# Banded attention with 32-row score pieces and a longer distance between its two score products

### Which function is being tuned?

```python
def _L1_attn_ref(x, Wq, bq, Wk, bk, Wv, bv, Wo, bo):
    EMBED_DIM, NUM_HEADS, WINDOW = 128, 16, 128
    B, S, E = x.shape
    H, D, W = NUM_HEADS, EMBED_DIM // NUM_HEADS, WINDOW
    scale = jnp.sqrt(jnp.asarray(D, x.dtype))
    q, k, v = heads(x @ Wq + bq), heads(x @ Wk + bk), heads(x @ Wv + bv)
    offs = jnp.arange(-W, W + 1)
    idx = jnp.arange(S)[:, None] + offs[None, :]
    valid = (idx >= 0) & (idx < S)
    idxc = jnp.clip(idx, 0, S - 1)
    k_win, v_win = k[:, :, idxc, :], v[:, :, idxc, :]
    scores = jnp.einsum('bhsd,bhswd->bhsw', q, k_win) / scale
    scores = jnp.where(valid[None, None], scores, -jnp.inf)
    attn = jax.nn.softmax(scores, axis=-1)
    out = jnp.einsum('bhsw,bhswd->bhsd', attn, v_win)
    return out.transpose(0, 2, 1, 3).reshape(B, S, E) @ Wo + bo
```

### What does the change do?

Each score product and each turned product is split into four, by 32 of its output partitions. A piece is multiplied only with the 288 columns that the band of its 32 positions can reach (fewer at the ends of a batch entry), and is written to its own 32 partitions of the same PSUM bank; the columns outside are not written. The four pieces count as one on the semaphore. In the order of TensorE the turned products run two heads further on: two of them come ahead of the alternating part, which then pairs scores of head h with the turned product of head h-2, and two are left for the end. On ScalarE the copies of the value products and of the turned heads move two exponentials back in the order.

```diff
--- before.py
+++ after.py
@@ -1898,6 +1898,7 @@
         loads = ((w[:], "a_w"), (wo[:], "a_wo"), (bias[:], "a_bias"), (mask[:], "a_mask"))
         LOADED = 16 * (len(loads) + 1)
         TURNED, VALUED = 2, 4
+        AHEAD = 2
         STEPS = NT + VALUED
         block = ctx.enter_context(nc.Block())
 
@@ -1913,10 +1914,10 @@
             lo, hi = near(t)
             return P * (1 + lo), P * (2 + hi)
 
-        def around(t):
-
-            lo, hi = near(t)
-            return slice(P * (t + lo), P * (t + hi + 1))
+        def reach(t, piece):
+
+            lo, hi = cols(t)
+            return max(lo, VW * piece), min(hi, VW * piece + 2 * P + VW)
 
         @block.sync
         def _(sp):
@@ -1928,23 +1929,29 @@
         def _(pe):
             def scores(t, h):
                 j, g = h // GROUP, h % GROUP
-                r, (c0, c1) = slice(VW * g, VW * g + VW), cols(t)
-                n = AH * t + h
+                r, n = slice(VW * g, VW * g + VW), AH * t + h
                 if n >= GROUP:
                     pe.wait_ge(mx_rdy, n - GROUP + 1)
-                pe.matmul(s_ps[g][:, c0:c1], qT[r, j, P * t:P * t + P], kT[r, j, around(t)], start=True, stop=True)\
-                  .then_inc(s_done, 1)
+                for piece in range(P // VW):
+                    c0, c1 = reach(t, piece)
+                    own, first = slice(VW * piece, VW * piece + VW), P * (t - 1)
+                    mm = pe.matmul(s_ps[g][own, c0:c1], qT[r, j, P * t + VW * piece:P * t + VW * piece + VW], kT[r, j, first + c0:first + c1],
+                                   start=True, stop=True, skip_group_check=True)
+                mm.then_inc(s_done, 1)
 
             def turned(t, h):
                 j, g = h // GROUP, h % GROUP
-                r, (c0, c1) = slice(VW * g, VW * g + VW), cols(t)
-                n = AH * t + h
+                r, n = slice(VW * g, VW * g + VW), AH * t + h
                 if n >= 2:
                     pe.wait_ge(p_rdy, n - 1)
                 if h == 0:
                     pe.wait_ge(qa_rdy, min(t + near(t)[1], NT - 1) + 1)
-                pe.matmul(t_ps[h % 2][:, c0:c1], kT[r, j, P * t:P * t + P], qT[r, j, around(t)], start=True, stop=True)\
-                  .then_inc(t_done, 1)
+                for piece in range(P // VW):
+                    c0, c1 = reach(t, piece)
+                    own, first = slice(VW * piece, VW * piece + VW), P * (t - 1)
+                    mm = pe.matmul(t_ps[h % 2][own, c0:c1], kT[r, j, P * t + VW * piece:P * t + VW * piece + VW], qT[r, j, first + c0:first + c1],
+                                   start=True, stop=True, skip_group_check=True)
+                mm.then_inc(t_done, 1)
 
             def turn_maxima(t):
                 pe.wait_ge(mx_rdy, AH * t + AH)
@@ -2013,18 +2020,21 @@
                     turn_maxima(s - 1)
                 if has(s - VALUED):
                     values(s - VALUED, (0, 1))
+                if has(s - TURNED):
+                    for h in range(AHEAD):
+                        turned(s - TURNED, h)
                 for h in range(GROUP, AH):
                     if has(s):
                         scores(s, h)
                     if has(s - TURNED):
-                        turned(s - TURNED, h - GROUP)
+                        turned(s - TURNED, h - GROUP + AHEAD)
                     if h == 7 and has(s - VALUED):
                         values(s - VALUED, (2, 3))
                     if h == 11 and has(s - VALUED):
                         turn_out(s - VALUED)
                 if has(s - VALUED):
                     turn_heads(s - VALUED)
-                for h in range(AH - GROUP, AH):
+                for h in range(AH - GROUP + AHEAD, AH):
                     if has(s - TURNED):
                         turned(s - TURNED, h)
                 if has(s - VALUED):
@@ -2059,9 +2069,9 @@
 
             for s in range(STEPS):
                 for h in range(AH):
-                    if h == 4 and has(s - VALUED):
+                    if h == GROUP + AHEAD and has(s - VALUED):
                         keep_out(s - VALUED)
-                    if h == 12 and has(s - VALUED):
+                    if h == 12 + AHEAD and has(s - VALUED):
                         keep_heads(s - VALUED)
                     if has(s - TURNED):
                         weights(s - TURNED, h)
```

### Where does the old version spend its time?

The page is one execution under the profiler, slowest core; times in us unless marked ns, Lnnn a source line. Parts: engine busy times, 40 slices in busy tenths (PEclk is TensorE's granted clock), DMA queues, the critical chain, the costliest instruction groups (busy, mean ns, idle before and its releaser), DMA issues. The chain is left out here.

```text
span 3101.3 us, 91235 instructions
## 1 busy us (share of the span) xinstructions
PE 2707.9 (87%) x37375; PEld 1824.3 (59%) x37375; DVE 1738.0 (56%) x3395; ACT 1476.6 (48%) x2703; POOL 1833.4 (59%) x3112
## 2 busy tenths in 40 slices
PE   4859999965989999989999999999999958999977
PEld 1228888852666666666666666666666635455445
DVE  5832222214767776677767777777777635334324
ACT  3722232212656666566666566656665622233233
POOL 0045666405988888888888887888888711121111
PEclk9967898756999999999999999999999987577668
DMA  1001111102111212122212212121111100000000
GB/s 31 0 22 34 44 38 35 30 17 110 52 42 50 60 52 71 50 57 60 59 48 63 67 52 57 52 78 43 42 49 45 43 11 13 1 1 1 1 12 14
DMA packets 113143, 124.58 MB, mean 40 GB/s; under 512 B 40782, under 2 KB 71262, under 8 KB 111966
## 3 DMA queue, kind: packets, MB, share of 16 engines
q1 hardware_dynamic: 111808, 117.52, 13.8%
q10 hardware_dynamic: 926, 1.27, 0.1%
HBM read 35.89 MB, written 8.91 MB: 14 GB/s over the span
## 5 line engine op out<-in xcount | busy, mean ns | idle before, releaser
L1719 POOL TENSOR_TENSOR l_rot_a<-l_rot_a,l_rot_b 128x512 f32<-128x512 f32 x384 | 483.9, 1275 | 109.8 <-DVE l_rot_b L1579 109.3
L1207 PE MATMUL l_A<-l_wts,l_H 128*128 128x512 f32 x768 | 416.1, 626 | 25.5 <-ACT l_H L1520 21.5
L1573 DVE TENSOR_TENSOR l_rot_a<-l_A,l_tab 128x512 f32<-128x512 f32 x384 | 264.9, 690 | 288.5 <-ACT l_sq L1439 276.2
L1728 POOL TENSOR_TENSOR l_qk<-l_rot_a,l_rn 128x512 f32<-128x512 f32 x384 | 388.7, 1044 | 21.2 <-POOLq L1766 20.9
L1439 ACT ACTIVATE l_sq<-l_A 128x512 f32<-128x512 f32 x384 | 231.0, 601 | 131.9 <-PE l_A L1207 128.3
L1445 ACT ACTIVATE l_pT<-l_T 128x512 f32<-128x512 f32 x192 | 108.8, 595 | 374.0 <-PE l_T L1253 373.7
L1579 DVE TENSOR_TENSOR l_rot_b<-l_A,l_tab 128x512 f32<-128x512 f32 x384 | 261.4, 681 | 0.0
L1583 DVE TENSOR_REDUCE l_ss<-l_sq 128x8 f32<-128x512 f32 x384 | 259.5, 676 | 0.0
L2048 ACT ACTIVATE a_pT<-a_t 128x384 f32<-128x384 f32 (+1 forms) x256 | 111.1, 463 | 261.4 <-PE a_t L1946 261.3
L1308 PE MATMUL l_T<-ident,l_qk 128*128 128x128 f32 x1536 | 210.3, 279 | 19.6 <-POOL l_qk L1728 14.4
L1308 PEld LDWEIGHTS l_T<-ident,l_qk 128*128 128x128 f32 x1536 | 174.9, 142 | 84.1 <-issue 58.0
(11 more groups left out here) (340 smaller groups left out, 5948.0 us busy)
## 6 DMA issues: line engine op xcount, KB each, us to landing
l_vw<-l_vn SPq DMA_DIRECT2D x384, 128.0 KB
l_vw<-l_vn SPq DMA_DIRECT2D x360, 64.0 KB
l_wts<-in_l_wts SPq DMA_DIRECT2D x18, 650.0 KB, 4.9
c_lower_out<-c_amt SPq DMA_DIRECT2D x16, 384.0 KB, 2.5
c_inv<-c_first_in SPq DMA_DIRECT2D x16, 384.0 KB, 3.4
l_tab<-in_l_tables SPq DMA_DIRECT2D x6, 1024.0 KB, 5.1
l_wts<-in_l_wts SPq DMA_DIRECT2D x6, 635.5 KB, 5.3
result<-x SPq DMA_DIRECT2D x4, 256.0 KB, 2.3
```

What stands on the lines that cost most here:

```text
L1207: pe.matmul(A[j % 2][:], cols(m), w_of(m)[:, C_QKV + 512 * j:C_QKV + 512 * j + 512], start=True, stop=True).then_inc(pq_done, 1)
L1573: dve.tensor_tensor(rot_a[p][:, j, :].rearrange("p (a d) -> p a d", d=DH), src.rearrange("p (a d) -> p a d", d=DH), table[:, a, t:t + 1, : ...
L1719: pool.tensor_tensor(rot_a[m % 2][:, j, :], rot_a[m % 2][:, j, :], rot_b[:, j, :], ALU.add).then_inc(rot_rdy, 1)
L1728: pool.tensor_tensor(qk[:, j, :].rearrange("p (a d) -> p a d", d=DH), rot_a[p][:, j, :].rearrange("p (a d) -> p a d", d=DH), rn[p][:, 8 * ...
```

### How fast was the old version?

| | |
|---|---|
| median of 3 runs | 3088.16 us |
| lowest, highest | 3087.06, 3107.86 us |
| profiled execution, its own time | 3103.04 us |
| its span in the profile | 3101.3 us |
| mean granted TensorE clock | 0.873 |
| PE (TensorE matmul) busy | 2707.9 us, 87% |
| PEld (weight load) busy | 1824.3 us, 59% |
| DVE (VectorE) busy | 1738.0 us, 56% |
| ACT (ScalarE) busy | 1476.6 us, 48% |
| POOL (GpSimd) busy | 1833.4 us, 59% |
| first score product, last turned product start | 2599.7 us, 2998.1 us |

### What happened to the run time?

The kernel now needs 3.6% less time.

The changed kernel takes 2985.43 us (median of 4 runs, 2966.34 to 2996.28) against 3092.11 us for the kernel before in the same comparison: ratio 0.964, 95% interval 0.9577 to 0.9703. It is faster by about 107 us.

The account below looks back on a forecast made before the run. TensorE was taken to set the pace of the second attention through products waiting on the same rows, not by throughput; 4 us a step over 16 steps, 64 us off 3088, gave 3024 us, range 2970 to 3082.

Parts of the forecast that it names:

- The way and the place: The change acts only in the second attention, where the exponential on ScalarE and maximum on VectorE mostly wait for TensorE.
- TensorE sets the pace, but not by throughput: Second attention: a step's score and turned product come on the same 32 rows, so the second waits for the first.
- A quarter fewer columns, without the row conflict, 20 to 25%: Second attention: 288 columns for 384 and no row conflict shorten products and their waits, 4 to 5 us a step.
- The price of four times the instructions: Added weight loads and matmuls: eight instructions of 288 columns take 0.57 us if row groups do not overlap, else less.
- The strongest rival: Pieces of neighbouring row groups do not overlap, added loads bind at half clock: 50 us more, 3138 us; 0.10 for slower.
- 4 us a step: Saving taken for each of 16 steps of the second attention, 64 us in all, as full clock covers part already.

### Why was the prediction right, and where its sum was off?

- **The way and the place: right.** The forecast was 3024 us (2970 to 3082) against 3088, from a stage in which ScalarE and VectorE wait for TensorE. Measured was 2985 us. The gain lies in the second attention alone: 15 of its steps went from 349.7 to 238.9 us, with the ScalarE and VectorE instructions unchanged in number and length.
- **Main cause.** In the kernel before, the score product of a head and the turned product beside it in the order use the same 32 rows of the array, so one runs behind the other, and the exponential and the next turned product wait for them. With the turned products two heads further on the two lie on different rows: with this alone, products whole, the kernel took 3020.3 us (ratio 0.976), which is 76 of the 107 us. With the pieces alone it took 3011.7 us (0.9737), with both 2985.4 us (0.964); both shorten the same waits, so the parts do not add. The pace of the exponentials, from start to start, says which part works at which clock:

| kernel | six heads at half clock, us | four heads at full clock, us |
|---|---|---|
| before | 7.02 (2645.37 to 2652.39) | 4.27 (2843.01 to 2847.28) |
| turned products two heads further on, whole products | 6.67 (2634.65 to 2641.32) | 3.39 (2700.48 to 2703.87) |
| the same, pieces over all 384 columns | 6.35 (2623.72 to 2630.07) | 3.36 (2664.62 to 2667.98) |
| the same, pieces of 288 columns (the change) | 5.38 (2643.73 to 2649.11) | 3.04 (2682.94 to 2685.98) |
| pieces of 288 columns, turned products where they were | 5.57 (2613.45 to 2619.02) | 3.56 (2652.93 to 2656.49) |
| pieces of 288 columns, turned products four heads further on | 5.57 (2631.26 to 2636.83) | 3.42 (2738.17 to 2741.59) |

  Taken in the order of the first four rows, at full clock the distance gives 0.88 of the 1.23 us and the columns 0.32 us. The four heads are those around the turning of the outputs; there two score products and a turned product now start within 0.06 us of each other, where before the turned products came 0.75 us after the score products. At half clock the columns give 0.97 of the 1.64 us, the distance 0.35 us and the cutting itself 0.32 us. Four heads further on, the two are on the same rows again: the pace at half clock is that of pieces where they were (5.57 us), and the kernel took 3042.7 us.
- **"TensorE sets the pace, but not by throughput": right at full clock only.** In the third step, at half clock, TensorE was busy for all of its 22.36 us before the change, and there the fewer columns saved most.
- **"A quarter fewer columns, without the row conflict, 20 to 25%": about right for the pace.** It fell by 23% at half clock (7.02 to 5.38 us) and by 29% at full (4.27 to 3.04 us). The columns alone are the smaller part of the gain in time: with pieces over all 384 columns the kernel took 2989.1 us, which the intervals do not tell from the change, and its stage was 20 us longer in the profile.
- **The price of four times the instructions: no bound here.** The prediction took 0.57 us a product at full clock if row groups did not overlap. At full clock the scores of four heads (16 pieces, 32 instructions) go through in 0.77 us, 0.19 us a head (first row, the changed kernel); at half clock in 1.26 us (second row, pieces at the old distance):

```profile
2737.11 0.77 PE L1938 MATMUL a_s<-a_kT,a_qT 32*32 32x288 f32 x32
```

```profile
2661.94 1.26 PE L1938 MATMUL a_s<-a_kT,a_qT 32*32 32x288 f32 x32
```

  The Trainium skill, in "TensorE: Matmul & The Clock Gate", Part 3 on row and column tiling, states that the array can be addressed in 32x32 tiles so that several matmuls run concurrently in it. This trace agrees: groups of four pieces, a group on each of three sets of rows, start 0.03 us apart and are each 0.45 us long. The strongest rival, 3138 us for lack of that overlap, is refuted. It was also priced too low by its own figures: the mean of 0.57 and twice that is 0.86 us, 0.25 us above the 0.61 us of before and not 0.1 us, which over 512 products is 128 us and not 50 us.
- **The size: the term "4 us a step" was too small.** Forecast were 64 us off, measured 107 us, so the time lies near the low end of the range. The term measured 110.8 / 15 = 7.4 us a step. Part of it is shorter work and waits: at half clock alone, step 3 lost 5.1 us. The rest is the granted clock of the stretch, 0.67 before and 0.82 after, which the sum left out. How much? An estimate: 2 x (1 - 0.67), or 0.66, of the 349.7 us were at half clock (231 us), 119 us at full. A full step before comes to 17.9 us (of the step of 21.68 us at 0.81, 8.2 us at half clock are a quarter of 32.66 us; the other three quarters took 13.4 us), after 15.92: a ratio of 0.89. At half clock the ratio lies between 20.57/32.66, or 0.63 (too low, as that step had some full clock), and 17.24/22.36, or 0.77. That gives 251 to 284 us at the clock of before, against 238.9 us. By this estimate the clock gave some 12 to 45 us, the shorter steps 66 to 99 us of the 111.
- **What stays open.** Why more clock is granted. Every variant with shorter steps had more of it (0.72 to 0.84, before 0.67), and full-array matmuls put into the sparse end of the steps did not raise it (0.64 and 0.79, without them 0.67 and 0.80). Open is also whether pieces overlap better than whole products on the same rows: pieces over all columns with the turned products in their old place were not run. Nor is it known why pieces over all columns were 31 us faster than whole products at the same distance (2989.1 and 3020.3 us), when the steps at equal clock differ by under 1 us; the stage had more clock, 0.84 against 0.78.

### What carries over to other kernels?

When two streams of 32-row matmuls alternate, look at which rows each pair of neighbours uses: a different row group for every neighbour let them start together here, and a distance longer by two heads was worth 76 of 3097 us. Splitting a product into 32*32 pieces, so that each goes over fewer columns, shortened the same waits, so expect the two not to add (76 and 85 us alone, 107 us together). At half clock, with TensorE busy throughout, look for columns to leave out first; at full clock, look for who waits for whom. Read such a stage by the idle time of the engines that wait for TensorE, and compare steps at one granted clock before giving the saving to the edit.

### What did the runs show of the hardware that was not expected?

- A 128*128 matmul of 128 columns, added ahead of each of the last four turned products of a step, cost 1.19 us at half clock (step 3 went from 22.36 to 27.11 us for four), where its own two instructions take 0.80 us; in the trace no neighbours overlap there by more than 0.07 us. 64 of them made the kernel 77 us slower (3169.5 against 3092.4 us). The Trainium skill, in "TensorEngine Tiling (Array Packing)", Key Properties, states that a change of tiling mode drains TensorE. The strict turns in the trace of that run agree.
- At half clock, eight instructions of whole score products (four heads, 384 columns) took 1.66 us, and the 32 instructions of their pieces (288 columns) 1.26 us. The ratio, 0.76, is that of the columns: four times the instructions cost nothing to be seen.
- The clock differs more from step to step than the change moves its mean (0.67 to 0.82): steps of the changed kernel ran from 15.92 us at 1.00 to 20.57 us at 0.59.
